# Second layer's attention: logits divided by the edge weight, and VectorE's leaky ReLU in two shorter steps

**Profiler page.** How to read it: one execution, slowest core, us unless ns; L and a number is a source line. 1 busy time by engine, 2 the same in 40 slices (tenths; PEclk the granted TensorE clock), 3 DMA queues, 4 the chain that set the end, 5 groups by cost and what they waited for, 6 DMA issues and landing times. The chain is left out here.

```text
span 1942.2 us, 19974 instructions
## 1 busy us (share of the span) xinstructions
PE 1516.2 (78%) x6620; PEld 617.9 (32%) x6700; DVE 1475.8 (76%) x1703; ACT 1215.3 (63%) x1438; POOL 223.9 (12%) x116
## 2 busy tenths in 40 slices
PE   5998758776678887678778787775977679999985
PEld 4664323332232223222222122233532143434332
DVE  4335348989839999899999999967766757887873
ACT  6666556764459996589888888863118824444432
POOL 0000067767300000000000000002001000000000
PEclk9999879999979998799999999986989969999998
DMA  8105312222222220344443444332446325555531
GB/s 318 55 1 214 157 54 69 63 65 70 74 88 87 87 87 22 136 135 163 152 162 130 152 162 162 131 104 71 184 161 201 124 89 172 165 172 162 173 108 44
DMA packets 83037, 239.25 MB, mean 123 GB/s; under 512 B 10531, under 2 KB 14766, under 8 KB 79086
## 3 DMA queue, kind: packets, MB, share of 16 engines
q1 hardware_dynamic: 82934, 237.96, 36.5%
HBM read 201.03 MB, written 36.90 MB: 123 GB/s over the span
## 5 line engine op out<-in xcount | busy, mean ns | idle before, releaser
L1434 ACT ACTIVATE l_E<-l_ps 128x1024 f32<-128x1024 f32 x256 | 252.3, 1012 | 28.7 <-PE l_ps L1383 28.4
L1428 ACT ACTIVATE l_ps<-l_X,l_ad 128x1024 f32<-128x1024 f32 x171 | 191.2, 1118 | 39.4 <-DVE l_X L1455 28.7
L2196 PE MATMUL l_acc<-l_W,l_hW 128*128 128x512 f32 x384 | 188.5, 614 | 12.5 <-DVE l_W L2336 6.0
L935 DVE TENSOR_TENSOR_SCAN l_hs<-l_dA,l_state,l_dBu 128x512 f32<-128x512 f32 x128 | 156.8, 1267 | 52.5 <-POOL l_dBu L679 39.1
L2285 ACT ACTIVATE l_U<-l_ps,l_e 128x1024 f32<-128x1024 f32 x96 | 106.7, 1112 | 139.7 <-PE l_ps L2185 139.7
L1394 PE MATMUL l_acc<-l_E,l_V 128*32 128x512 f32 x1024 | 140.5, 621 | 64.9 <-ACT l_E L1434 41.9
L1380 PE MATMUL l_ps<-l_rows,ident_b 128*128 128x512 bf16 x489 | 153.5, 392 | 42.5 <-DMA l_BT<-adj_masks 19.8
L1226 ACT ACTIVATE l_t<-l_masked,l_ad 128x1024 bf16<-128x1024 f32 x180 | 180.9, 1257 | 0.0
L2336 DVE TENSOR_TENSOR l_W<-l_U,adjT 128x1024 f32<-128x1024 f32 x96 | 117.4, 1223 | 64.1 <-ACT l_U L2285 63.6
L1455 DVE SCALAR_TENSOR_TENSOR l_X<-adjT,w_L_eW,l_AS 128x1024 f32<-128x1024 f32 x128 | 157.1, 1278 | 5.4 <-DMA l_AS<-l_as_rows 5.4
L1455 DVE SCALAR_TENSOR_TENSOR l_X<-adjT,w_L_eW,x_nat 128x1024 f32<-128x1024 f32 x128 | 157.2, 1278 | 0.0
(11 more groups left out here) (326 smaller groups left out, 2517.5 us busy)
## 6 DMA issues: line engine op xcount, KB each, us to landing
l_BT<-adj_masks SPq DMA_DIRECT2D x128, 512.0 KB, 3.3
l_mk<-l_masks SPq DMA_DIRECT2D x96, 512.0 KB, 3.6
adjT<-in_adjT SPq DMA_DIRECT2D x16, 1024.0 KB, 5.7
l_bc<-l_b_rows SPq DMA_DIRECT2D x64, 256.0 KB, 3.0
l_masks<-l_mk SPq DMA_DIRECT2D x32, 512.0 KB, 3.7
adj_bf<-l_adj_b SPq DMA_DIRECT2D x32, 256.0 KB, 2.0
adj_masks<-l_mask SPq DMA_DIRECT2D x16, 512.0 KB, 2.9
l_BT<-l_masks SPq DMA_DIRECT2D x16, 512.0 KB, 3.8
```

What stands on the lines that cost most here:

```text
L935: v.tensor_tensor_scan(hs[:, g % HR, cb, :], dA[:, (CB * g + cb) % AR, :], dBu[:, g % 2, cb, :], state[:, g % DS, cb:cb + 1], ALU.mult, AL ...
L1428: act.activation(ps[:, g % PR, :, :].rearrange("p q c -> p (q c)"), X[:, g % XR, :], ACT.Prelu, bias=ad[:, jb, h:h + 1], alpha=0.2).then_i ...
L1434: act.activation(E[:, g % ER, :], ps[:, g % PR, :, :].rearrange("p q c -> p (q c)"), ACT.Exp).then_inc(s_e, 1)
L2196: mm = pe.matmul(acc[:, q, :], hW[:, jb, :], W[:, g % 2, ds(q * CH, CH)], start=jb == 0, stop=jb == NB - 1, skip_group_check=True)
```

**Starting point.**

- median of three: 1947.12 us (1942.95 to 1953.84)
- profiled execution: 1943.93 us, span 1942.2 us
- busy, whole span: PE 78%, DVE 76%, ACT 63%, POOL 12%
- X, first start in the attention: 794.10 us
- last Prelu of the attention starts: 1288.7 us
- windows 795 to 1296 us, busy: DVE 480.07, ACT 435.34, PE 394.37 of 501.00 us

**Reference program.**

```python
attn = a_src[:, None, :] + a_dst[None, :, :]
attn = attn + adj_matrix[:, :, None] * edge_W[:, 0] + edge_b
mask = (adj_matrix > 0)[:, :, None]
attn = jnp.where(mask, attn, -jnp.inf)
attn = jnp.where(attn >= 0, attn, ALPHA * attn)      # ALPHA = 0.2
attn = jax.nn.softmax(attn, axis=1)
h_out = jnp.einsum('ijh,jhd->ihd', attn, h).reshape(n, H * D)
```

**Patch.** With the edge weight eW pulled out of the logits, X of a Prelu unit is adj - nd with nd = -a_src / eW, and the Prelu has eW as its scale. The row nd is made in the projection by a third block of weights, `-att_src / eW`. A VectorE unit uses max(adj + a_dst / eW, nd), which is one maximum, plus one multiple of adj; together they are the leaky ReLU up to a scale (0.8 |eW|), a term per j (the bias of the exponential) and a term per i. The term per i is split into three bf16 rows that `pick` adds in the same matmul as the row of maxima. An eW near zero is replaced by a very small number. Three of eight units are on VectorE instead of one of three; the ring of X grows from three to four buffers and Y goes.

```diff
+WEAK = 1e-20
 def layer2_project(...):
-                sp.dma_start(as_rows, asr[:, :]).then_inc(s_ass, 16)
+                sp.dma_start(nd_rows, asr[:, :]).then_inc(s_ass, 16)
...
-                pe.wait_ge(s_att, 2)
+                pe.wait_ge(s_att, 3)
...
-                    pe.matmul(tp[0:H2, c, :], att[:, 0:H2], h2T[:, ds(c * CH, CH)], start=True, stop=True).then_inc(s_asp, 1)
+                    pe.matmul(tp[0:H2, c, :], att[:, 2 * H2:], h2T[:, ds(c * CH, CH)], start=True, stop=True).then_inc(s_asp, 1)
...
+                v.scalar_tensor_tensor(weak[:, :], first, -1.0, first, ALU.mult, ALU.max).then_inc(s_ph, 1)
...
+                v.reciprocal(inv, eW).then_inc(s_ph, 1)
...
+                v.reciprocal(descale, scale)
...
+                v.tensor_tensor(pick[:, :], k.ident_b[:, ds(H2, H2)], k.ident_b[:, ds(2 * H2, H2)], ALU.add).then_inc(s_ph, 1)
...
+                v.scalar_tensor_tensor(att[:, 2 * H2:], att[:, 0:H2], -1.0, inv, ALU.mult, ALU.mult).then_inc(s_att, 1)
 def layer2_maxima(...):
+                step(v.tensor_tensor(turned[:, :, :], srcn[:, :, :], row(of_heads["far"]), ALU.mult))
+                step(v.tensor_tensor(turned[:, :, :], turned[:, :, :], rn[:, :, 0:H2], ALU.add))
+                step(v.tensor_tensor(turned[:, :, :], turned[:, :, :], row(of_heads["descale"]), ALU.mult))
+                split_bf16(step, v, turned[:, :, :], [rn[:, :, ds(n * H2, H2)] for n in (1, 2, 3)], rest[:, :, :])
...
+                v.tensor_tensor(cj[:, :, :], ad[:, :, :], row(of_heads["inverse"]), ALU.mult)
+                v.tensor_tensor(bj[:, :, :], ad[:, :, :], row(of_heads["near"]), ALU.mult)
 def layer2_attend(...):
-        LEAKY_ON_VECTOR = (0, 0, 1)
-        PR, XR, ER, BR = 3, 3, 3, 2
+        LEAKY_ON_VECTOR = (0, 0, 1, 0, 0, 1, 0, 1)
+        PR, XR, ER, BR = 3, 4, 3, 2
...
-                        pe.matmul(ps[:, g % PR, q, :], k.ident_b[:, ds(h, 1)].broadcast_to([P, P]), rows[:, i], start=False, stop=False, skip_group_check=True)
+                        pe.matmul(ps[:, g % PR, q, :], (pick if on_vector[g] else k.ident_b)[:, ds(h, 1)].broadcast_to([P, P]), rows[:, i], start=False, stop=False, skip_group_check=True)
...
-                    act.activation(ps[...], X[:, g % XR, :], ACT.Prelu, bias=ad[:, jb, h:h + 1], alpha=0.2).then_inc(s_la, 1)
+                    act.activation(ps[...], X[:, g % XR, :], ACT.Prelu, bias=ad[:, jb, h:h + 1], scale=of_heads["edge"][:, h:h + 1], alpha=0.2).then_inc(s_la, 1)
...
+                    if on_vector[g]:
+                        act.activation(E[:, g % ER, :], src, ACT.Exp, bias=bj[:, jb, h:h + 1], scale=of_heads["scale"][:, h:h + 1]).then_inc(s_e, 1)
+                    else:
+                        act.activation(E[:, g % ER, :], src, ACT.Exp).then_inc(s_e, 1)
...
-                    v.scalar_tensor_tensor(X[:, g % XR, :], k.adj_rows(jb, half * HALF, HALF), w["L2_eW"][:, h:h + 1], AS[h % 2][:, ds(half * HALF, HALF)],
-                                           ALU.mult, ALU.add).then_inc(s_x, 1)
+                    if on_vector[g]:
+                        v.scalar_tensor_tensor(X[:, g % XR, :], a, cj[:, jb, h:h + 1], nd, ALU.add, ALU.max).then_inc(s_x, 1)
+                    else:
+                        v.tensor_tensor(X[:, g % XR, :], a, nd, ALU.subtract).then_inc(s_x, 1)
...
-                    v.tensor_scalar(Y[:, :], X[:, g % XR, :], ad[:, jb, h:h + 1], 0.2, ALU.add, ALU.mult).then_inc(s_sl, 1)
-                    v.wait_ge(s_sl, n + 1)
...
-                    v.scalar_tensor_tensor(ps[...], X[:, g % XR, :], ad[:, jb, h:h + 1], Y[:, :], ALU.add, ALU.max).then_inc(s_lv, 1)
+                    v.scalar_tensor_tensor(ps[...], k.adj_rows(jb, half * HALF, HALF), of_heads["linear"][:, h:h + 1],
+                                           X[:, g % XR, :], ALU.mult, ALU.add).then_inc(s_lv, 1)
```

More of the change, by code:

```diff
@@ L1076, in layer2, with layer2_project @@
         rows = k.sb(ctx, "l2_rows", [P, N], BF16)
-        as_rows = k.nc.dram_tensor("l2_as_rows", (H2, N), F32, kind="Internal").ap()
-        layer2_project(k, w, V, ad, srcn, as_rows)
-        layer2_maxima(k, w, ad, srcn, rows)
+        nd_rows = k.nc.dram_tensor("l2_nd_rows", (H2, N), F32, kind="Internal").ap()
+        per_head = k.sb(ctx, "l2_per_head", [P, 7, H2])
+        of_heads = dict(zip(("edge", "inverse", "scale", "descale", "linear", "near", "far"), (per_head[:, n, :] for n in range(7))))
+        pick = k.sb(ctx, "l2_pick", [P, H2], BF16)
+        layer2_project(k, w, V, ad, srcn, nd_rows, of_heads, pick)
+        cj = k.sb(ctx, "l2_cj", [P, NB, H2])
+        bj = k.sb(ctx, "l2_bj", [P, NB, H2])
+        layer2_maxima(k, w, ad, srcn, rows, of_heads, cj, bj)
         hout = k.sb(ctx, "l2_hout", [P, NB, D])
-        layer2_attend(k, w, V, ad, rows, as_rows, hout)
+        layer2_attend(k, of_heads, V, ad, rows, nd_rows, hout, pick, cj, bj)
         layer2_fuse(k, hout)
-def layer2_project(k, w, V, ad, srcn, as_rows):
+def layer2_project(k, w, V, ad, srcn, nd_rows, of_heads, pick):
     with ExitStack() as ctx:
@@ L1090, in layer2_project @@
         h2T = k.sb(ctx, "l2_h2T", [P, N])
-        att = k.sb(ctx, "l2_att", [D, 2 * H2])
+        att = k.sb(ctx, "l2_att", [D, 3 * H2])
+        weak = k.sb(ctx, "l2_weak", [P, H2])
         w = {**w, **load_weights(k, ctx, [("L2_WT", [D, D]), ("L2_src", [D, 1]), ("L2_dst", [D, 1]), ("head_mask", [D, H2])])}
@@ L1094, in layer2_project @@
         asr = k.sb(ctx, "l2_asr", [H2, N])
-        s_asp, s_asc = k.sem("l2p_as_product"), k.sem("l2p_as_rows")
-        s_ass = k.sem("l2p_as_stored")
+        s_asp, s_asc = k.sem("l2p_nd_product"), k.sem("l2p_nd_rows")
+        s_ass, s_ph = k.sem("l2p_nd_stored"), k.sem("l2p_per_head")
         Vv = V[:, 0:NB * H2 * VW].rearrange("p (b h d) -> p b h d", h=H2, d=VW)
@@ L1119, in _ @@
                     pe.matmul(vp[:, b // 4 % 3, ds(b % 4 * P, P)], hT[:, ds(b * P, P)], w["L2_WT"][:, :], start=True, stop=True).then_inc(s_v, 1)
-                pe.wait_ge(s_att, 2)
+                pe.wait_ge(s_att, 3)
                 for c in range(NC):
                     pe.wait_ge(s_h2Tc, c + 1)
-                    pe.matmul(tp[0:H2, c, :], att[:, 0:H2], h2T[:, ds(c * CH, CH)], start=True, stop=True).then_inc(s_asp, 1)
+                    pe.matmul(tp[0:H2, c, :], att[:, 2 * H2:], h2T[:, ds(c * CH, CH)], start=True, stop=True).then_inc(s_asp, 1)
                 for b in range(NB):
                     pe.wait_ge(s_h2Tc, b // 4 + 1)
-                    pe.matmul(ap[:, b, :], h2T[:, ds(b * P, P)], att[:, :], start=True, stop=True).then_inc(s_a, 1)
+                    pe.matmul(ap[:, b, :], h2T[:, ds(b * P, P)], att[:, 0:2 * H2], start=True, stop=True).then_inc(s_a, 1)
             @block.scalar
@@ L1138, in _ @@
             def _(v):
+                eW, inv, scale, descale, linear, near, far = (of_heads[n] for n in ("edge", "inverse", "scale", "descale", "linear", "near", "far"))
+                first = w["L2_eW"][:, :]
+                v.scalar_tensor_tensor(weak[:, :], first, -1.0, first, ALU.mult, ALU.max).then_inc(s_ph, 1)
+                v.wait_ge(s_ph, 1)
+                v.tensor_scalar(weak[:, :], weak[:, :], WEAK, 2.0 * WEAK, ALU.is_lt, ALU.mult).then_inc(s_ph, 1)
+                v.wait_ge(s_ph, 2)
+                v.tensor_tensor(eW, weak[:, :], first, ALU.add).then_inc(s_ph, 1)
+                v.wait_ge(s_ph, 3)
+                v.tensor_scalar(near, eW, 0.0, None, ALU.is_lt).then_inc(s_ph, 1)
+                v.scalar_tensor_tensor(scale, eW, -1.0, eW, ALU.mult, ALU.max).then_inc(s_ph, 1)
+                v.reciprocal(inv, eW).then_inc(s_ph, 1)
+                v.wait_ge(s_ph, 5)
+                v.tensor_scalar(scale, scale, 0.8, None, ALU.mult).then_inc(s_ph, 1)
+                v.wait_ge(s_ph, 7)
+                v.reciprocal(descale, scale)
+                v.tensor_scalar(linear, near, -1.5, 0.25, ALU.mult, ALU.add).then_inc(s_ph, 1)
+                v.tensor_scalar(far, near, -0.8, 1.0, ALU.mult, ALU.add).then_inc(s_ph, 1)
+                v.wait_ge(s_ph, 9)
+                v.tensor_scalar(near, near, 0.8, 0.2, ALU.mult, ALU.add)
+                v.tensor_tensor(pick[:, :], k.ident_b[:, ds(H2, H2)], k.ident_b[:, ds(2 * H2, H2)], ALU.add).then_inc(s_ph, 1)
+                v.wait_ge(s_ph, 10)
+                v.tensor_tensor(pick[:, :], pick[:, :], k.ident_b[:, ds(3 * H2, H2)], ALU.add)
                 for n, name in enumerate(("L2_src", "L2_dst")):
                     v.tensor_scalar(att[:, ds(n * H2, H2)], w["head_mask"][:, :], w[name][:, 0:1], None, ALU.mult).then_inc(s_att, 1)
+                v.wait_ge(s_att, 1)
+                v.scalar_tensor_tensor(att[:, 2 * H2:], att[:, 0:H2], -1.0, inv, ALU.mult, ALU.mult).then_inc(s_att, 1)
                 v.memset(V[:, NB * H2 * VW:], 0.0)
@@ L1148, in _, with layer2_maxima @@
                 v.tensor_copy(ad[:, :, :], ap[:, :, H2:])
-def layer2_maxima(k, w, ad, srcn, rows):
+def layer2_maxima(k, w, ad, srcn, rows, of_heads, cj, bj):
```

(47 more changed lines are left out.)

**Outcome.** The edit saved 0.97% of the run time.

| | before | after |
|---|---|---|
| median | 1945.86 us (4 runs, 1942.95 to 1953.84) | 1926.24 us (4 runs, 1923.57 to 1930.46) |
| ratio to before | | 0.9903 (95%: 0.9880 to 0.9926) |
| profiled execution, span | 1942.2 us | 1921.8 us |
| first X of the attention starts | 794.1 us | 795.8 us |
| last division of a head starts | 1297.0 us | 1279.7 us |

The kernel got 19.6 us faster. The attention starts 1.7 us later and ends 17.3 us earlier in the profiled executions; the other 3 us of the spans' 20.4 lie behind it, in code that the change leaves alone. (The last Prelu is that of unit 255 before and of unit 254 after, hence the two divisors.)

The account below looks back on a forecast made before the run. The prediction took VectorE to bound the attention before, and VectorE and ScalarE nearly equally after, with ScalarE's waits on TensorE added. 1947 - 29 + 3 = 1921 us, set to 1918 for the longer ring of X; range 1900 to 1938.

Parts of the forecast that it names:

- That VectorE limits before: Second layer's attention before the change: VectorE sets the 1.935 us a unit, its own operations summing to 1.908, ScalarE's to 1.731.
- VectorE's prices after: Attention after the change: a VectorE subtraction costs 1.223 us, priced like another layer's fp32 tensor-tensor, a maximum 1.228, a linear term 1.294.
- The sum of 1.710 us a unit: VectorE after the change: five subtractions, three maxima and three linear terms take 13.68 us for eight units, 1.710 a unit.
- ScalarE at 1.732 us a unit after: Attention after the change: five Prelus, five plain exponentials and three with a bias take ScalarE 13.86 us for eight units.
- the contrary case: Scale lengthens Prelus and three exponentials by 0.1 us, three PSUM buffers miss the lag: 1.96 us a unit, 1956 us; slower 0.06.
- the 1.82 that the prediction had put there: Attention after the change: a unit takes 1.82 us, with 0.09 of the 0.11 us of ScalarE's waits on TensorE counted.
- The predicted saving of 29 us: Attention: 0.115 us saved on each of 256 units, 29 us in all.
- ScalarE's waits on TensorE at 0.09 us a unit: Attention after the change: of ScalarE's 0.11 us a unit idle for TensorE before exponentials, 0.09 comes onto the path.
- 1918 us: Whole kernel after the change: forecast time, set below the summed 1921 us because a longer ring of X may shorten waits.
- Its 1.908 us for VectorE before: Attention before: three X operations and one two-step leaky ReLU cost VectorE 5.72 us for three units, 1.908 a unit.
- 3 us for the small added operations: Projection and maxima: some 25 small vector operations near 0.25 us each, partly under other work, charged at 3 us.
- A longer ring of X to shorten the waits: Attention: waits may be smaller with a longer ring of X, so the forecast went from 1921 to 1918 us.

**Why the prediction was right, and where its size was off.**

The main cause: VectorE set the pace of the attention, the change made its work per unit cheaper and moved Prelus from ScalarE to it, and ScalarE, slowed by its new scale columns, then set the pace at a level only slightly lower: where nothing is waited for, a unit takes 1.857 us before and 1.8125 after, 11 of the attention's 18 us. The stops at the turns from one head to the next became shorter too, which gave some 12 us, and some 5 us of new short waits stand against that. The kernel as a whole got 19.6 us faster. Two kernels show that neither half of the change does it alone. The new, cheaper VectorE operations at the old share of one unit in three took 1947.9 us, ratio 1.0013 to before: VectorE, 96% busy before, was 84% busy, and ScalarE had become the limit at the same pace, 1.863 us a unit in quiet stretches against 1.857. The new share of three in eight with the old operations took 1954.7 us, ratio 1.0045, with VectorE 98.7% busy. Both together took 1926.2 us, 0.9903.

The points one by one:

- That VectorE limits before: right. It was busy 327.8 of 340 us, and giving it more of its old work made the kernel 8 us slower, while 0.091 us more on each of ScalarE's Prelus in the kernel before changed nothing that is clear of noise (ratio 1.0010, 0.9995 to 1.0025).
- VectorE's prices after (1.223 us for the subtraction, 1.228 for the maximum, 1.294 for the linear term): right as means of one operation, 1.217, 1.277 and 1.291 us. The sum of 1.710 us a unit was too high even so: back to back each starts 0.07 to 0.09 us before the one ahead of it ends (one at 1107.03 us lasts 1.28 us and the next starts at 1108.22), and VectorE was busy 1.62 us a unit (304.4 us less 8.1 at the turns, over 183 units). As VectorE no longer limits, this did not move the forecast. That fp32 tensor-tensor operations of one size cost the same in two layers was a sound reading.
- ScalarE at 1.732 us a unit after: this step failed in size. The prediction carried the Prelu over at 1.119 us and took the exponential with a bias from another layer at 1.112, and left out the per-partition scale that both now read; the scale's 0.1 us stood only in the contrary case. The Prelu takes 1.209 us and that exponential 1.190, so the same sum of five Prelus, five plain and three scaled exponentials is 5 x 1.209 + 5 x 1.007 + 3 x 1.190 = 14.65 us, 1.831 a unit. With both columns replaced by a constant the operations fell to 1.118 and 1.102 us, and the unit from 1.863 to 1.813 us; that is the 1.82 that the prediction had put there. The predicted saving of 29 us became (1.934 - 1.863) x 256 = 18 us.
- A page of the Trainium skill states the price: "ScalarE: Activation LUTs", section "What ACT_TABLE_LOAD costs", says that each per-partition pointer operand of an ACTIVATE adds about 93 ns. The trace agrees: 91 ns for the Prelu's scale, 87 ns for the exponential's.
- The contrary case, longer Prelus and exponentials and a kernel of 1956 us: its lengthening came true almost to the figure, its consequence did not. That case also had the three PSUM buffers failing to cover the lag; ScalarE's waits on TensorE in fact fell from 20.4 to 8.3 us in 340 us.
- ScalarE's waits on TensorE at 0.09 us a unit: twice what was measured; 8.3 us over 183 units is 0.045. The prediction spread them evenly, but before they came in a few pieces of up to 4.3 us at the turns of the heads, where TensorE waits for VectorE's copy of the sums (19.2 us in six turns before, 9.0 after). That the turns became shorter is mostly the new share's doing, and not because VectorE no longer lags. With the old operations at three of eight units VectorE was 98.7% busy and lagged most, yet the attention lost only 9.0 us above its quiet pace, against 19.7 before. With the new operations at one of three units VectorE had time to spare (84% busy), and the turns still cost 15 us. The longest wait for the copy was 3.8 to 4.4 us in the three kernels with one unit in three on VectorE, and 1.5 to 2.0 us in the four with three in eight.
- That 1918 us came within 8 us of 1926.2 is in part luck. Without waits ScalarE took 1.8125 us a unit where the prediction had 1.732, and all waits came to 0.05 us where it had 0.09, so one error takes back half of the other. Its 1.908 us for VectorE before, near the 1.934 measured, was made up of other parts too: 1.857 without waits and 0.077 at the turns.
- 3 us for the small added operations: the first X starts 1.7 us later. The wait for the spread rows still ends last there (4.7 us, 5.4 before).
- A longer ring of X to shorten the waits: no effect that is clear of noise. With three buffers in place of four the changed kernel took 1929.0 us, ratio 0.9898 (0.9856 to 0.9941), and X waited for nothing either way.

What stays open: with the scale columns gone the medians give 7 us, the attention in the two profiles 13 us. How much of the columns' cost would come back is known only to lie about there, and not the 20 us that ScalarE's shorter operations would give if nothing else waited. Where the new short waits come from is open as well: TensorE waited 23.3 us of 340 for the transfers of the mask, 10.3 before, and no run changed these transfers. TensorE's granted clock in the same stretch was 0.97 of full speed before and 0.99 after; what that is worth was not separated.

**What to carry to other kernels.**

When work leaves the engine that limits, add up the next engine's work with the operations as they will be, each new per-partition operand included; here the two sums were 1.908 and 1.731 us a unit, and the second rose to 1.831 while the first fell. A cheaper operation and a new share between two engines are one change: price every share with the new costs; here the new operations alone gained nothing, the new share alone cost 8 us, and both together gained 20. An average wait per unit can hide a few long waits at a turn of a loop; look at the longest of them before it is spread over all units. Here shorter turns gave some 12 us and the quiet pace 11, and a sum of operations shows the second alone.

**What the runs showed that was not expected.**

A Prelu that follows an exponential does not overlap with it, while an exponential overlaps with what stands ahead of it. In the changed kernel's timeline a Prelu starts 0.09 to 0.10 us after the exponential before it has ended (1112.01 + 1.00 to 1113.10), and an exponential starts 0.06 us before the Prelu ahead of it ends (1107.52 + 1.21 to 1108.67). An exponential behind another starts 0.09 us before that one ends (1108.67 + 1.00 to 1109.58). By the program's order the Prelu needs the PSUM buffer that this very exponential has just read; that this makes the gap was not tested. Five such gaps in eight units are about 0.5 of the 14.50 us.

The turns are not alike in the kernel before. The period with a turn takes 7.25 us at the two heads whose first unit stands at the start of the share's pattern of three, and 8.55 to 9.63 us at the other five. In the changed kernel a head's 32 units are four whole patterns of eight, and all seven turns take 15.56 to 15.58 us. Whether the pattern or the rings of three buffers, which also fall differently at each head, make the difference was not tested.
